# A decoder layer: constants by a one-row product, context conversion on GpSimd, two stages reordered, and twenty products at the head of TensorE's program

### What does this kernel compute?

```python
ln = lambda x: (x - mean(x)) / sqrt(var(x) + 1e-5)
# 1: a product under a band mask
attn = einsum('ds,td->st', w1, w2) * sparse_mask
x = x + gelu(einsum('bds,st->bdt', ln(x), attn) + b2)
# 2: quantised product with the context
fq = lambda v, s, z: (clip(round(v / s + z), 0, 255) - z) * s
x = x + fq(ln(x), s1, z1) @ fq(ctx, s2, z2)
# 3: feed-forward, with adapters chosen by lora_start_indices
x = x + ln(x) @ weight.T + bias + adapters
```

### Which lines change?

- The four scales and zero points and the start indices are loaded to one partition (`row`) at the head of ScalarE's program, spread over 128 partitions by a product of one row, and the constants are worked out at the head of VectorE's program (before: five broadcast loads during stage one, constants after the fourth mask).
- The conversion of context codes to bf16 (`ctx_round`) goes from VectorE to GpSimd. The first context product takes its tiles one by one.
- Stage one: w1 split into three buffers where there were two, w2 and w1 loads ahead of the masks, the first norm's transposes ahead of the last block.
- Stage two: a new order of the lists of all engines and other PSUM banks for some groups.
- Twenty 128x128 bf16 products of the identity, whose result nothing reads, at the head of TensorE's program.

```diff
+W1_BUFFER = (0, 1, 2, 1, 0, 1, 0, 1)
-FIRST_GROUPS = [("ln1", 0), ("ln1", 1), ("w", 0), ("w", 1), ("w", 2), ("w", 3), ("ln1", 2), ("w", 4), ("w", 5),
-                ("ln3", 0), *(("w", n) for n in range(6, ktiles))]
+FIRST_GROUPS = [("ln1", 0), ("w", 0), ("ln1", 1), ("w", 1), ("w", 2), ("ln1", 2), ("w", 3),
+                ("w", 4), ("w", 5), ("w", 6), ("ln3", 0), ("w", 7)]
-OTHER_BANKS = {g_weight(n): fb for n in (0, 2, 4)} | {g_weight(5): xb}
+FB_GROUPS = [('ln1', 1), ('w', 3), ('w', 4), ('w', 6)]
+XB_GROUPS = [('w', 1), ('ln1', 2)]
...
 # SyncE, stage one
-mask_block(0)
-for s in range(ktiles - 1):
-    w1_block(s + 1)
-    if s < ktiles - 2:
-        w2_tile(s + 2)
-    mask_block(s + 1)
+w2_tile(2)
+w1_block(1)
+for s in range(ktiles - 3):
+    w1_block(s + 2)
+    w2_tile(s + 3)
+    mask_block(s)
...
 # TensorE, head and stage one
 pe.wait_ge(const_done, IDENTITIES)
+for n in range(20):
+    pe.matmul(fb[0][:, 0:P], ident_b[:, :], ident_b[:, :], start=True, stop=True, skip_group_check=True)
+pe.wait_ge(const_done, IDENTITIES + 1)
+pe.wait_ge(cst_step, 1)
+pe.matmul(xb[0][:, 0:4 + nstart], xa[0:1, :], row[:, :], start=True, stop=True).then_inc(row_spread, 1)
 ...
-    attn_block(s)
+    if s < ktiles - 1:
+        attn_block(s)
 transposes(ln1[:, :], G_LN1_0, ln1_done, 1)
+attn_block(ktiles - 1, outside_windows)
...
 # TensorE, first context product
+if arriving:
+    for k in range(ktiles - 1):
+        pe.wait_ge(q2_done, k + 1)
+        for h in range(2):
+            product(k, h)
...
 # TensorE, stage two
 def first_steps():
-    mix(0)
-    ln1_transposes(1)
-    weight_transposes(0, 1)
-    mix(1)
-    weight_transposes(1, 4)
-    transpose_q(0)
-    xattn(0, 0)
-    ln1_transposes(2)
-    weight_transposes(4, 6)
-    open_fb()
-    ln3_transposes(0)
-    mix(2)
-    ffn(0, 0, range(kh))
-    weight_transposes(6, 7)
-    transpose_q(1)
-    ffn(0, 0, range(kh, ktiles))
-    weight_transposes(7, 8)
-    xattn(1, 0)
-    ln1_transposes(3)
-    ffn(0, 1, range(ktiles - 2))
-    transpose_q(2)
-    ffn(0, 1, range(ktiles - 2, ktiles))
+    weight_transposes(0)
+    mix(0)
+    ln1_transposes(1)
+    weight_transposes(1)
+    weight_transposes(2)
+    mix(1)
+    ln1_transposes(2)
+    weight_transposes(3)
+    mix(2)
+    transpose_q(0)
+    weight_transposes(4)
+    xattn(0, 0)
+    weight_transposes(5)
+    transpose_q(1)
+    weight_transposes(6)
+    xattn(1, 0)
+    ln3_transposes(0)
+    open_fb()
+    weight_transposes(7)
+    ffn(0, 0, range(4))
+    ln1_transposes(3)
+    ffn(0, 0, range(4, 8))
+    ffn(0, 1, range(6))
+    transpose_q(2)
+    ffn(0, 1, range(6, 8))
     xattn(2, 0, lambda: ln3_transposes(1))
...
 # ScalarE, head
+for n, v in enumerate((s1, s2, z1, z2)):
+    act.dma_start(row[:, n:n + 1], v.partition_broadcast(1)).then_inc(small_in, 16)
+act.dma_start(row_i[:, :], lora_start.partition_broadcast(1)).then_inc(small_in, 16)
...
 # VectorE
 dve.wait_ge(small_in, SMALL_LOADS)
+cstep(dve.tensor_copy(row[:, 4:4 + nstart], row_i[:, :]))
+dve.wait_ge(row_spread, 1)
+cstep(dve.tensor_copy(ld4[:, :], xb[0][:, 0:4]))
+cstep(dve.tensor_copy(starts[:, :], xb[0][:, 4:4 + nstart]))
...
+constants()
 for n in range(2):
     wt_lo(n, G_W2 + n)
+bias_rows()
...
-    if s == 3:
-        constants()
-    if s == 4:
-        bias_rows()
...
-def ctx_round(c, p):
-    dve.wait_ge(ctxv_done, c + 1)
-    dve.tensor_scalar(q2[:, bass.ds(c, 1), :], codes(c, p).rearrange("p (o n) -> p o n", o=1), ZI[:, 1:2],
-                      None, ALU.subtract).then_inc(q2_done, 1)
 # GpSimd
+def ctx_round(c):
+    pool.wait_ge(ctxv_done, c + 1)
+    pool.tensor_scalar(q2[:, c, :], codes(c), ZI[:, 1:2], None, ALU.subtract).then_inc(q2_done, 1)
 def first_steps():
-    quantiser(0)
-    rsqrt_of(0, 2)
-    rsqrt_of(2, 0)
-    quantiser(1)
+    rsqrt_of(0, 1)
+    rsqrt_of(0, 2)
+    ctx_round(0)
+    ctx_round(1)
+    ctx_round(2)
+    quantiser(0)
+    ctx_round(3)
+    ctx_round(4)
+    ctx_round(5)
+    ctx_round(6)
+    quantiser(1)
+    ctx_round(7)
     ...
```

More of the change, by code:

```diff
@@ L44 @@
 IDENTITIES = 4
-CONST_STEPS = 22
-CONSTS = 15
+CONST_STEPS = 25
+CONSTS = 16
 FILL_STEPS = 9
@@ L128, in decoder_layer @@
         nnz_d = sb("nnz_d", [P, 1], F32)
-        starts = sb("starts", [P, nstart], I32)
+        starts = sb("starts", [P, nstart], F32)
+        row = sb("row", [1, 4 + nstart], F32)
+        row_i = sb("row_i", [1, nstart], I32)
         lsel = sb("lsel", [P, 16], F32)
@@ L145, in decoder_layer, with w1_split, ctx_at @@
         mask_at = (fbuf[:, 0, :], fbuf[:, 1, :], xt[:, 3, :], xt[:, 2, :])
-        CTX_SLOTS = (2, 3, None, None, 4, 5, 6, 7)
-        def ctx_at(c, p):
+        CTX_SLOTS = (2, 3, 4, 5, 6, 7, None, None)
+        W1_BUFFER = (0, 1, 2, 1, 0, 1, 0, 1)
+        def w1_split(s):
+            n = W1_BUFFER[s]
+            if n < 2:
+                return lnw[:, n, 0, :, :], lnw[:, n, 1, :, :]
+            return tuple(a[:, kh:, :].rearrange("p k w -> p (k w)")[:, 0:d].rearrange("p (k c) -> p k c", c=P)
+                         for a in attn)
+        def ctx_at(c):
+            p = c % 2
             slot = CTX_SLOTS[c] if isinstance(c, int) and c < ktiles else None
@@ L349, in mask_block, with ctx_tile, x1_load, x2_load @@
                 sp.dma_start(mask_at[s % 4], maskv[s]).then_inc(mask_in[s % 4], 16)
[L351 to L357, removed]
+            def ctx_tile(c):
+                if isinstance(c, int) and c < ktiles:
+                    slot = CTX_SLOTS[c]
+                    if slot is not None:
+                        sp.wait_ge(w1lo_done, slot + 1)
+                    sp.dma_start(ctx_at(c), cf[c]).then_inc(ctx_first[c], 16)
                 else:
                     sp.wait_ge(q2_done, c - 1)
[L360 to L364, removed]
+                    sp.dma_start(ctx_at(c), cf[c]).then_inc(ctx_in_s[c % 2], 16)
+            def x1_load():
+                sp.dma_start(xt[:, 1, :], xf[1]).then_inc(x_first[1], 16)
+            def x2_load():
+                sp.wait_ge(attn_masked, ktiles)
+                sp.dma_start(xt[:, 2, :], xf[2]).then_inc(x_in, 16)
             w2_tile(0)
@@ L368, in _ @@
             w2_tile(1)
-            mask_block(0)
-            for s in range(ktiles - 1):
-                w1_block(s + 1)
-                if s < ktiles - 2:
-                    w2_tile(s + 2)
-                mask_block(s + 1)
+            w2_tile(2)
[4 more added lines that the diff above has]
+                mask_block(s)
                 if s == 2:
                     sp.dma_start(xt[:, 0, :], xf[0]).then_inc(x_first[0], 16)
-            sp.dma_start(xt[:, 1, :], xf[1]).then_inc(x_first[1], 16)
-            for c in range(0, ktiles, 2):
-                ctx_pair(c)
+            w1_block(ktiles - 1)
+            for s in range(ktiles - 3, ktiles):
+                mask_block(s)
             def weight_tile(n):
@@ L386, in weight_tile @@
                 sp.dma_start(raw[:, n % 4, :], wv[n]).then_inc(raw_in[n % 4], 16)
[L388 to L391, removed]
+            weight_tile(0)
+            ctx_tile(0)
+            x1_load()
+            ctx_tile(1)
+            ctx_tile(2)
             sp.wait_ge(flags_ready, 1)
@@ L413, in _, with bias_load, b2_load @@
                 sp.nop()
+            def bias_load():
+                sp.wait_ge(t32_ready, 2 * g_weight(ktiles - 4) + 2)
+                sp.dma_start(bias_all, bias.partition_broadcast(P)).then_inc(bias_in, 16)
+            def b2_load():
+                sp.wait_ge(t32_ready, 2 * g_weight(ktiles - 3) + 2)
+                sp.dma_start(b2_all, b2.partition_broadcast(P)).then_inc(b2_in, 16)
             def first_steps():
                 stage_dense(0)
-                weight_tile(4)
[L418 to L426, removed]
-                load_x(3)
-                for c in range(ktiles + 2, 2 * ktiles - 2, 2):
-                    ctx_pair(c)
+                x2_load()
+                weight_tile(1)
+                weight_tile(2)
+                stage_dense(1)
+                ctx_tile(3)
+                ctx_tile(4)
+                ctx_tile(5)
+                weight_tile(3)
+                stage_dense(2)
+                weight_tile(4)
+                ctx_tile(6)
+                ctx_tile(7)
+                load_x(3)
+                weight_tile(5)
+                weight_tile(6)
+                bias_load()
+                weight_tile(7)
+                ctx_tile(8)
+                ctx_tile(9)
+                b2_load()
+                ctx_tile(10)
+                ctx_tile(11)
+                ctx_tile(12)
+                ctx_tile(13)
+                ctx_tile(14)
                 store(0)
                 load_x(4)
-                ctx_pair(2 * ktiles - 2)
+                ctx_tile(15)
             def stage_dense(i):
@@ L450, in load_x @@
                 sp.wait_ge(x_in, 16 * (t - 2))
+                if isinstance(t, int) and t == 3:
+                    sp.wait_ge(attn_masked, ktiles)
```

(219 more changed lines are left out.)

124 lines of the change are left out of this document (64 added, 60 removed).

### What did one profiled run look like?

How to read it: one execution, slowest core, us unless ns; L and a number is a source line. 1 busy time by engine, 2 the same in 40 slices (tenths; PEclk the granted TensorE clock), 3 DMA queues, 4 the chain that set the end, 5 groups by cost and what they waited for, 6 DMA issues and landing times.

```text
span 247.7 us, 3693 instructions
## 1 busy us (share of the span) xinstructions
PE 216.6 (87%) x1274; PEld 179.1 (72%) x1274; DVE 155.5 (63%) x289; ACT 104.3 (42%) x156; POOL 52.1 (21%) x107
## 2 busy tenths in 40 slices
PE   3399969669576829999999999999999999999994
PEld 2298958569464529867787698688788778868883
DVE  0546599856855984988777677477568567256211
ACT  3437433264783536383727433442342531332100
POOL 5335774630301030211012013013003001101000
PEclk9999997998797967999999999999999999999999
DMA  7999999594226570404530220220040020020031
GB/s 238 388 393 372 375 400 418 219 351 162 87 70 195 185 236 0 169 11 161 202 142 0 95 81 0 85 85 0 0 169 0 0 87 0 3 85 3 1 126 42
DMA packets 17560, 34.89 MB, mean 141 GB/s; under 512 B 1794, under 2 KB 9986, under 8 KB 17540
## 3 DMA queue, kind: packets, MB, share of 16 engines
q1 hardware_dynamic: 16816, 34.61, 38.4%
q10 hardware_dynamic: 724, 0.01, 0.2%
HBM read 30.42 MB, written 4.19 MB: 140 GB/s over the span
## 4 chain that ended last, share of the span: by engine, by line
PE 67%; DVE 15%; ACT 5%; POOL 4%; DMA 4%; issue 3%; SPq 1%; DVEq 0%; ACTq 0%; POOLq 0%
PE fb L685 32%; PE yb L601 10%; PE xb L626 8%; PE tb L479 7%; PE yb L494 5%; DMA raw<-in_L_attn_w 4%; DVE bn L996 3%; DVE wt_lo L976 2%; POOL lnw L1319 2%; DVE lnw L976 2%; PE xb L617 2%; DVE ln L1003 1%; DVE xt L1168 1%; PE yb L577 1%; ACT craw L774 1%
## 5 line engine op out<-in xcount | busy, mean ns | idle before, releaser
L685 PE MATMUL fb<-wt_hi,lnw 128*128 128x512 f32 x256 | 84.0, 397 | 0.0
L685 PEld LDWEIGHTS fb<-wt_hi,lnw 128*128 128x128 f32 x256 | 48.1, 188 | 9.6
L685 PE MATMUL fb<-wt_lo,lnw 128*128 128x512 f32 x128 | 49.9, 390 | 0.0
L1306 POOL TENSOR_TENSOR veps<-mv,powc 128x1 f32<-128x1 f32 x24 | 4.6, 190 | 145.2 <-DVE mv L999 145.0
L601 PE MATMUL yb<-attn_hi,lnw 128*128 128x200 f32 (+2 forms) x160 | 33.5, 303 | 0.0
L996 DVE BATCH_NORM_STATS2 bn<-xt 128x6 f32<-128x512 f32 (+1 forms) x48 | 30.8, 683 | 2.6 <-issue 0.7
L494 PE MATMUL yb<-wt_hi,lnw 128*128 128x272 f32 (+1 forms) x128 | 28.0, 310 | 3.4 <-POOL lnw L1319 3.4
L626 PE MATMUL xb<-q,q1t 128*128 128x512 bf16 x128 | 30.0, 380 | 1.1 <-ACT q1t L841 1.1
L768 ACT ACTIVATE lnw<-tb 128x512 fp32r<-128x512 f32 x32 | 17.4, 592 | 28.6 <-PE tb L479 28.6
L601 PEld LDWEIGHTS yb<-attn_hi,lnw 128*128 128x128 f32 x160 | 28.3, 211 | 0.6
L976 DVE TENSOR_TENSOR lnw<-tb,lnw 128x512 fp32r<-128x512 f32 x32 | 20.5, 680 | 13.0 <-ACT lnw L768 13.0
(11 more groups left out here) (92 smaller groups left out, 285.4 us busy)
## 6 DMA issues: line engine op xcount, KB each, us to landing
craw<-in_ctx SPq DMA_DIRECT2D x10, 512.0 KB, 5.0
raw<-in_L_attn_w SPq DMA_DIRECT2D x8, 512.0 KB, 9.5
q<-in_L_attn_w SPq DMA_DIRECT2D x8, 512.0 KB, 8.7
xt<-in_x SPq DMA_DIRECT2D x8, 512.0 KB, 5.0
raw<-in_L_ffn_weight SPq DMA_DIRECT2D x8, 512.0 KB, 4.5
out<-xt SPq DMA_DIRECT2D x7, 512.0 KB, 2.6
q<-in_ctx SPq DMA_DIRECT2D x6, 512.0 KB, 8.7
fbuf<-in_L_attn_sparse_mask SPq DMA_DIRECT2D x4, 512.0 KB, 8.4
```

The source lines that it names most:

```text
L685: last = pe.matmul(fb[h][:, :], ln3_buffer(i)[:, l, k, :], wt[r][:, k, cols], start=False, stop=(k == ktiles - 1 and m == 2), skip_group_c ...
```

### What were the times without the change?

| | before |
|---|---|
| median of 3 runs | 251.35 us |
| the profiled execution | 249.8 us |
| its span in the trace | 247.7 us |
| TensorE (PE) busy | 216.6 us (87%) |
| VectorE (DVE) busy | 155.5 us (63%) |
| ScalarE (ACT) busy | 104.3 us (42%) |
| GpSimd (POOL) busy | 52.1 us (21%) |

### Did it help?

The kernel now needs 3.0% less time.

The changed kernel takes 244.68 us (median of 4 runs, 243.4 to 245.26) where the kernel before takes 252.11 us in the same comparison: a ratio of 0.970, with an interval of 0.961 to 0.979. It is 3% faster. 240 us was forecast, with 233 to 247 as the range.

A forecast was written before the change was run, and what follows sets the result against it. TensorE, not kept fed before 92 us, was taken to bound the end. About half of 19.0 us idle (9.5 to 11) plus about 2 of clock, less 1 at the head: 251.35 - 11.4 = 240 us, range 233 to 247.

The forecast's parts named there:

- TensorE is the engine that the end follows up to 92 us: Before 92 us TensorE is not kept fed, 19.0 us idle from 30.9 to 92.1 us; each microsecond saved there shortens the end.
- The constants cost 1 to 2 us at the head: Moving the constants from 31.35 to 36.76 us to the head makes TensorE's first transposes wait, losing 1 to 2 us.
- VectorE is relieved of eight conversions: Among weight parts TensorE waits for, 5.1 us at the longest, VectorE loses eight conversions, 6 us of work, to GpSimd.
- One conversion on GpSimd takes 1.2 to 2.4 us: Before the first context product, one-input GpSimd conversions take 1.2 to 2.4 us each; eight take 10 to 19 us.
- The 18 us: Time from the first mix's beginning to the first context product, within which eight GpSimd conversions must be ready: roughly 18 us.
- The new order covers the split of one tile with the products of another: Mixes and weights go side by side, so products of another tile cover one tile's split; no separate size given.
- About half of the 19.0 us idle and 2 us of clock come back: Between 30.9 and 92.1 us, 9.5 to 11 us of TensorE's idle time and about 2 us of low clock return.
- that sum of 11.4 us: Total gain forecast before 92 us: about half the idle time plus about 2 us of clock, less 1 at the head.
- The way to not faster: GpSimd needs 2.4 us or more per conversion and slows VectorE; small loads cost TensorE 4 us: 253 us; slower 0.07.
- The twenty products are worth under 1 us either way: The unused products at the head of TensorE's program change the time by under 1 us in either direction.

### Why the forecast held and where its sum did not

The main cause of the measured outcome: the constants at the head and the new orders of the two stages take about 6% off the kernel, and the move of the context's conversions to GpSimd gives about half of it back. With the whole change the ratio is 0.970; with the conversions returned to VectorE in the same new order it is 0.941, 234.4 us.

The forecast went by these steps:

- TensorE is the engine that the end follows up to 92 us, and is not kept fed there; what is saved before is saved at the end. Right. The steady part, from the mix of the fifth tile of x to the end, took 105.9 us before and 106.2 us after, and that mix began 5.2 us earlier, against 4.9 us off the span.
- The constants cost 1 to 2 us at the head and free VectorE in the middle of stage one, where they had taken it from 31.35 to 36.76 us. Right in kind, with the head under-priced. The first product block of stage one, which now stands behind the constants, began 2.3 us later (16.4 against 14.15 us); stage one still ended 2.6 us earlier, and the first mix began 3.8 us earlier. With the head and stage one's part of the change alone, and stage two as before, the ratio was 0.979 and the steady part began 4.2 us earlier.
- VectorE is relieved of eight conversions that stand among the parts that TensorE waits for. Wrong as a gain. With the conversions moved to GpSimd and nothing else changed, the kernel was 1.2% slower (0.3% to 2.2%), and TensorE's 5.1 us wait for a weight's low part stayed at 4.9 us. Between 51.9 and 98 us VectorE had 4.9 us less to do, but TensorE's idle time grew from 14.1 to 15.6 us and its granted clock fell from 0.81 to 0.75. In the new order VectorE had room for the conversions: with all of them returned to it, it worked 12.16 us of a stretch of 12.80 in which it had 5.06 us of work in the changed kernel, and the kernel was 3 to 4% faster for it.
- One conversion on GpSimd takes 1.2 to 2.4 us, and the first context product needs eight of them roughly 18 us after the first mix begins, so they are ready just in time. This is the step that failed. A conversion takes 2.9 us; eight of them, with two sets of small steps between them, ran from 59.6 to 86.5 us, 26.9 us instead of 10 to 19. They also began 8.5 us after the first mix and 6.4 us after their first codes were there, behind two norm roots in GpSimd's list, and ended 35 us after the first mix. The 18 us has no row behind it either: with the conversions on VectorE that product began 23.3 us after the first mix. An estimate from these rows: at 2.37 us each, and begun at the same time, the eight would still have ended near 82 us. TensorE waited 7.2 us for them in three pieces and then ran at a mean granted clock of 0.75 for 11 us. The price took a two-input fp32 pass (2.37 us) as the upper bound for a one-input pass with other types, and no row said so.
- The new order covers the split of one tile with the products of another. Right, and under-priced. With stage two as before, the steady part begins at 137.6 us; with stage two's new order and the conversions on VectorE it begins at 126.3 us, 11.3 us earlier, and of the waits for VectorE's low parts in stage two (5.1 us once and 4.9 us in two pieces before) the longest left is 1.1 us.
- About half of the 19.0 us idle and 2 us of clock come back. TensorE's idle time in the whole span fell by 4.9 us, from 31.1 to 26.2, and its busy time not at all. Two errors of opposite sign met in that sum of 11.4 us: by the traces the head and the new orders were worth 15.5 us (4.2 and 11.3), and GpSimd cost 10.3 us that were not in it, which leaves 5.2 us of gain by the traces. The forecast of 240 us lay 4.7 us under the measured time (the trace of the kernel before is of an execution 1.6 us faster than the 251.35 us from which the forecast was counted). That the range held is in part luck: had the orders been worth only the 11.4 us, the time would by this reckoning have been about 249 us, outside 233 to 247.
- The way to not faster (GpSimd at 2.4 us and more for each conversion, slowing VectorE beside it, and 4 us lost at the head: 253 us). Its first part came true with 2.9 us, and the kernel was faster all the same, as the new orders were worth more than GpSimd cost.
- The twenty products are worth under 1 us either way. Without them the ratio was 0.968 against 0.970, no difference that can be told.

That the loss comes from the conversions ahead of the first context product, and not from GpSimd's work as such, is shown by the kernel with only the first eight conversions back on VectorE: 235.05 us, with the other eight still on GpSimd at 2.88 us each. Between those first eight stand the norm steps of the first two tiles, and TensorE's own wait for the conversions was not told apart from what came of their lateness. Left open too: how much of the 10.3 us would come back if GpSimd began the conversions at 53.2 us instead of 59.6, or if each of them were half as long, neither of which was measured, and what each single part of stage one's and stage two's change is worth by itself.

### What carries over to other kernels?

Before work goes to an engine that is mostly idle, price one operation there with its own types, and set the whole series of them against the moment at which its first reader is ready; an idle engine four times slower makes a new critical chain where a series is due, and costs nothing where none is (eight conversions cost 3 to 4% in one place and nothing that could be told in the other). When a change has many parts, one run that returns a single part can show a better kernel than either end.

### What did the runs show of the hardware?

- GpSimd's pass from uint8 to bf16 with one constant per partition, 128x1024, has medians of 2.84 to 2.85 us in each kernel that has it and means of 2.85 to 3.07 us by group (single ones up to 3.79 us), against 0.75 us on VectorE.
- A VectorE pass can take much longer beside a pass of GpSimd, though neither reads or waits for what the other makes. The normalisation of the first tile takes 2.88 us instead of 0.81 us. The changed kernel's trace has it beside GpSimd's two-input pass (start us, us), first on VectorE and then on GpSimd:

```profile
38.03 2.88 DVE L1070 TENSOR_SCALAR ln<-xt,mv,rstd 128x1024 f32<-128x1024 f32 x1 [0.78 <-POOL rstd L1371]
```

```profile
37.96 2.39 POOL L1381 TENSOR_TENSOR lnw<-q,lnw 128x1024 fp32r<-128x1024 f32 x1
```

  It ends 0.56 us after GpSimd's pass, as if it had got little done beside it; the same pass took 2.82 us before, again beside a w1 split of GpSimd (46.62 to 48.96 us). This is a reading of the overlap and was not tested by itself. "GPSIMD Engine Reference" of the Trainium skill, section "1. Specifications", says that the two engines share their SBUF interfaces and collide where VectorE runs a two-port mode or has two inputs in SBUF; the trace agrees that they collide, and does not show in which mode VectorE's pass ran. Beside the one-input conversions the same normalisation is slowed less or not at all: it took 1.54 us at 110.47 and at 119.82 us, each time just behind the start of a conversion (110.35 and 119.70 us), and 0.80 us at 61.17 us, in the midst of one.
- Twenty bf16 products at the head of TensorE's program, followed by 3.2 us of waiting, left the transposes behind them at 1.97 us for eight, exactly as without them.
